# One transfer for the first group of x, one slot without a Newton half, and identity products in TensorE's waits

**Trace summary.** The page is one execution under the profiler, slowest core; times in us unless marked ns, Lnnn a source line. Parts: engine busy times, 40 slices in busy tenths (PEclk is TensorE's granted clock), DMA queues, the critical chain, the costliest instruction groups (busy, mean ns, idle before and its releaser), DMA issues.

```text
span 910.5 us, 40301 instructions
## 1 busy us (share of the span) xinstructions
PE 810.9 (89%) x16957; PEld 685.0 (75%) x16957; DVE 575.9 (63%) x3478; ACT 368.7 (40%) x2000; POOL 86.9 (10%) x201
## 2 busy tenths in 40 slices
PE   5899999989899899898998998998998989988976
PEld 4577667778788787787777887887877877777765
DVE  3442525446767767767667777677677677776654
ACT  3565756443434334334334334343343343343322
POOL 3212204110000000000000000000000000000000
PEclk6688999985555555555555555555555555555555
DMA  6200000000000000000000000000000000000000
GB/s 147 57 1 1 0 1 1 1 1 3 4 6 7 3 6 6 3 6 6 4 6 4 6 6 4 6 6 3 6 7 3 6 6 4 6 4 6 6 4 8
DMA packets 7452, 8.51 MB, mean 9 GB/s; under 512 B 1343, under 2 KB 6557, under 8 KB 7271
## 3 DMA queue, kind: packets, MB, share of 16 engines
q1 hardware_dynamic: 6897, 5.66, 2.8%
q10 hardware_dynamic: 118, 0.26, 0.1%
q0 software_dynamic: 256, 0.01, 0.0%
HBM read 4.62 MB, written 1.31 MB: 7 GB/s over the span
## 4 chain that ended last, share of the span: by engine, by line
PE 82%; ACT 7%; DVE 6%; issue 3%; DMA 1%; POOL 0%; POOLq 0%
PE ps L1401 42%; PE ps L1407 11%; PE ps L1242 8%; PE ps L1301 6%; DVE h_hi L432 3%; PE ps L1316 3%; ACT addend L808 3%; PE ps L1415 3%; PE ps L1224 1%; PE ps L1231 1%; DMA x_sb<-in_x 1%; PE ps L1212 1%; PE ps L1160 1%; PE ps L1174 1%; PE ps L1176 1%
## 5 line engine op out<-in xcount | busy, mean ns | idle before, releaser
L1401 PE MATMUL ps<-h_hi,w_first 128*128 128x8 f16 x2552 | 267.4, 170 | 64.6 <-DVE h_hi L432 64.5
L1401 PEld LDWEIGHTS ps<-h_hi,w_first 128*128 128x128 f16 x2552 | 220.1, 104 | 117.5 <-DVE h_hi L432 117.5
L1401 PE MATMUL ps<-h_hi,w_rest 128*128 128x8 f16 x5104 | 276.7, 168 | 0.0
L1401 PEld LDWEIGHTS ps<-h_hi,w_rest 128*128 128x128 bf16 x5104 | 240.8, 105 | 0.1
L798 ACT ACTIVATE tanh_r<-ps 128x16 f32<-128x16 f32 x320 | 58.6, 183 | 260.5 <-PE ps L1407 260.5
L1407 PE MATMUL ps<-h_lo,w_first 128*128 128x8 f16 x2560 | 160.1, 168 | 0.1
L1401 PE MATMUL ps<-rh_hi,w_first 128*128 128x8 f16 x1276 | 136.6, 173 | 12.0 <-DVE rh_hi L1067 1.0
L1401 PEld LDWEIGHTS ps<-rh_hi,w_first 128*128 128x128 f16 x1276 | 109.6, 104 | 39.0 <-DVE rh_hi L1067 1.3
L1401 PE MATMUL ps<-rh_hi,w_rest 128*128 128x8 f16 x2552 | 138.6, 168 | 0.0
L432 DVE TENSOR_TENSOR_SCAN h_hi<-coef,addend 128x32 f16<-128x32 f32 x320 | 73.1, 229 | 85.1 <-ACT addend L808 85.1
L1401 PEld LDWEIGHTS ps<-rh_hi,w_rest 128*128 128x128 bf16 x2552 | 121.8, 105 | 0.0
(11 more groups left out here) (204 smaller groups left out, 1361.7 us busy)
## 6 DMA issues: line engine op xcount, KB each, us to landing
x_sb<-in_x SPq DMA_DIRECT2D x3, 500.0 KB
out<-res SPq DMA_DIRECT2D x20, 64.0 KB, 2.0
W_sb<-in_L_tok_W SPq DMA_DIRECT2D x1, 606.0 KB
W_sb<-in_L_tok_W SPq DMA_DIRECT2D x1, 384.0 KB
wnat<-in_L_ffn_Wwr SPq DMA_DIRECT2D x1, 256.0 KB, 4.7
wnat<-in_L_ffn_Wwz SPq DMA_DIRECT2D x1, 256.0 KB, 10.7
wnat<-in_L_ffn_Ww SPq DMA_DIRECT2D x1, 256.0 KB, 9.6
x_sb<-in_x SPq DMA_DIRECT2D x1, 250.0 KB
```

Source lines behind the costliest of these rows:

```text
L1401: mm(gate(c, j, g, m), w[:, m * 128:(m + 1) * 128], state[:, k * NB:(k + 1) * NB], start=False, stop=False, skip_group_check=True)
```

**Starting point.**

- median of 3 runs: 910.74 us
- the profiled execution's own time: 912.27 us
- its span, first to last instruction: 910.5 us
- TensorE busy: 810.9 us, 89%
- VectorE / ScalarE / GpSimd busy: 575.9 / 368.7 / 86.9 us
- mean granted TensorE clock: 0.585 of full speed

**Task.**

```
fr    = rfft(patches); feats = [abs(fr), angle(fr)]           # 101 + 101 numbers per patch
h     = gelu(feats @ W1 + b1) @ W2 + b2                       # 202 -> 808 -> 128
A_bar = (I + dt/2 A) @ inv(I - dt/2 A); B_bar = dt inv(...) B # 32x32, dt a mean of log_dt
s_t   = tanh(A_bar s_{t-1} + B_bar layernorm(h)_t)            # 320 steps
h     = h + (s C^T + layernorm(h) D) W_out^T + b_out
g_t   = gated recurrence over layernorm(h), 256 wide          # 320 steps
out   = h + sigmoid(g Wo^T + bo)
```

**Patch.** SyncE's queue brings group 0 of x in one transfer (`load(0)`), and ScalarE's queue starts with log_dt. VectorE takes the even and odd parts ahead of the log_dt arithmetic. `dtcol` is copied after the patches, from bank 3 instead of 5. WARM goes from 26 to 52. In TensorE's opening stand groups of 6 or 12 further identity products (`busy`), each into a bank that is free there. Slot (1, 0, 0) is left out like (1, 1, 0), so each Newton half from number 25 on stands one slot later, the last one in (5, 2, 0) instead of (5, 1, 2).

```
-WARM = 26
+WARM = 52
+BUSY = 6
...
-            if (n, m, slot) == (1, 1, 0):
+            if (n, m, slot) in ((1, 0, 0), (1, 1, 0)):
                 return True
...
-            sp.dma_start(x_sb[0:64, 0, :], x[0:NB // 2, 0:CP, :]).then_inc(x_in[0], 16)
+            load(0)
...
-            act.dma_start(x_sb[64:128, 0, :], x[NB // 2:NB, 0:CP, :]).then_inc(x_in[0], 16)
...
-            act.wait_ge(su_pe, 1)
-            a.activation(dtcol[:], bank(5)[:, 0:1], ACT.Copy, scale=1.0 / DM).then_inc(su_act, 1)
             for h in range(2):
                 copy_patches(0, h)
+            act.wait_ge(su_pe, 1)
+            a.activation(dtcol[:], bank(3)[:, 0:1], ACT.Copy, scale=1.0 / DM).then_inc(su_act, 1)
...
+            even_odd(dve, v, 0)
             dve.wait_ge(su_act, 1)
             v.tensor_scalar(dtrow[:], dtrow[:], 1e-4, 1.0, ALU.max, ALU.min).then_inc(su_dve, 1)
             dve.wait_ge(su_dve, 1)
             v.reduce_sum(dtsum[:], dtrow[:], AX).then_inc(su_dve, 1)
-            even_odd(dve, v, 0)
...
+            def busy(count, b):
+                for _ in range(count):
+                    tr(bank(b)[:, 0:128], ident[:], ident[:])
+
             pe.wait_ge(consts, 1)
-            for _ in range(WARM):
-                tr(bank(6)[:, 0:128], ident[:], ident[:])
+            busy(WARM, 6)
+            transposes(0, 0)
+            transposes(0, 1)
+            busy(BUSY, 6)
             pe.wait_ge(su_dve, 2)
             pe.wait_ge(consts, 16)
-            mm(bank(5)[:, 0:1], ones_row[:], dtsum[:], start=True, stop=True).then_inc(su_pe, 1)
-            transposes(0, 0)
+            mm(bank(3)[:, 0:1], ones_row[:], dtsum[:], start=True, stop=True).then_inc(su_pe, 1)
             pe.wait_ge(su_act, 2)
-            transposes(0, 1)
             spectra(0, 0)
...
             spectra(0, 1)
+            busy(2 * BUSY, 0)
...
+            busy(BUSY, 0)
             newton(1)
             tr(bank(5)[:, 0:128], Wout_sb[:], ident[:]).then_inc(su_pe, 1)
+            busy(BUSY, 0)
             newton(2)
             transposes(1, 0)
             for i in range(3, 6):
+                busy(BUSY, 4)
                 newton(i)
...
             for i in range(6, EARLY):
+                if i == 6:
+                    pe.wait_ge(im_read, 2)
+                busy(2 * BUSY, 7)
                 newton(i)
+            busy(BUSY, 7)
             pe.wait_ge(su_act, 6)
```

More of the change, by code:

```diff
@@ L424, in even_odd @@
             xs = x_sb[:, g, :].rearrange("p (s n) -> p s n", s=NS)
-            eng.wait_ge(x_in[g], 16 if g else 32)
+            eng.wait_ge(x_in[g], 16)
             ops.tensor_copy(even[:, g, :, 0:KP + 1:KP], xs[:, :, 0:KP + 1:KP])
@@ L1276, in serial @@
                     i = SLOTS[n, m, slot]
-                    if n % 2 and (m, slot) == (0, 0):
+                    if n % 2 and (n, m, slot) == min(key for key in SLOTS if key[0] == n):
                         pe.wait_ge(re_read, min(n + 3, 2 * NP))
```

**Forecast.** Up to 33.57 us the date x lands was taken to bound the opening, then TensorE at the low clock. -4.3 - 0.8 + 0.7 - 2.7 - 0.1 = -7.2 gave 903.5 us, range 899 to 909.5.

**After the run.** Run time went down by 0.84%.

The changed kernel takes 903.86 us (median of 4 runs, 902.64 to 903.97) against 911.18 (910.69 to 911.68) beside it: a ratio of 0.9916, 95% interval 0.9900 to 0.9932, so 7.3 us faster. Forecast were 7.2 us, to 903.5. The profiled execution took 903.81 us, its span is 901.7.

A forecast was written before the change was run, and what follows sets the result against it.

The forecast's parts named there:

- Part 1: Start: group 0 of x in one transfer lands at 8.0 instead of 12.28, group 1 at 12.3; 4.3 us gained.
- Parts 2, 3: Opening: 52 products leave TensorE warm for the transposes, 0.8 us gained; reordered small copies and reads cancel.
- Part 4: Products between the Newton halves fit waits, except those ahead of half 7 and the first `up`: 0.7 us lost.
- Part 5: First `up`s, 33.57 to 39.22 before, run at the high clock: 2.7 us gained, 0 if it is not high.
- Part 6: Slot (1, 0, 0) left empty: the 1.07 wait at the turn to group 1 goes, only 0.1 us gained.
- group 1's low stretch: Low clock near group 1's first piece, forecast to be still there; no gain counted.
- swapped copies: Later Newton halves swap one copy against two at each slot; costed at nothing, bounded either way by 1.07 us.
- Part 2: Start: 52 identity products end at 9.2, before transposes due at 9.4, which then run warm; 0.8 us gained.
- Rival A: The clock holds in group 1: 4.0 us more gained, 899.5 us; chance 0.13.
- Rival B: The clock falls within the opening, in the waits the products leave: 3.1 us gained, 907.6 us; chance 0.22.
- Rival C: x lands no sooner, bytes limiting it; added products run at the low clock: 4.0 us slower, 914.7; chance 0.08.
- Rival D: No transposes raise the clock, so identity products stay slow: 4.4 us slower, 915.1 us; chance 0.02.

The follow-up runs named there:

- e4: The changed kernel with a Newton half in slot (1, 0, 0) again: 903.61 us, ratio 0.9909 to the kernel before.
- e1: The kernel before with group 0 of x in one transfer and nothing else changed: 905.00 us, ratio 0.9930 to the kernel before.
- e2: The changed kernel with group 0 of x in two halves again, one on each queue: 908.29 us, ratio 0.9960 to the kernel before.
- f3: The changed kernel without the 12 products ahead of Newton half 7 and the six before the first `up`: 900.53 us, ratio 0.9874 to the kernel before.
- g1: The changed kernel with f2's and f3's edits together and `WARM = 40`: 898.57 us, ratio 0.9849 to the kernel before.
- g4: g1 with 22 products instead of 12 ahead of Newton half 6 and three instead of none ahead of half 7: 896.97 us, ratio 0.9853 to the kernel before.
- f2: The changed kernel with 20 more identity products ahead of the `down`s of piece (1, 0): 899.13 us, ratio 0.9860 to the kernel before.
- e3: The changed kernel with the 52 first products and none of the later groups (`BUSY = 0`): 902.78 us, ratio 0.9920 to the kernel before.
- g3: g1 without the products between the Newton halves (`BUSY = 0`): 900.82 us, ratio 0.9888 to the kernel before.
- after: The changed kernel as first measured and profiled: 903.86 us, ratio 0.9916 to the kernel before.
- f1: The changed kernel run again unaltered, on another series' chip: 902.91 us, ratio 0.9904 to the kernel before.
- f4: The kernel before with group 0 of x in one transfer and no identity products at all: 907.76 us, ratio 0.9950 to the kernel before.

**Why the prediction was right.**

The total came out at 7.3 against 7.2, and every term that the sum priced has its sign and nearly its size in the trace. Read between the two profiled executions, from the opening to the end of the tokens:

| term | forecast | measured | read from |
|---|---|---|---|
| x lands sooner (Part 1) | -4.3 | -4.59 | first even 12.28, 7.69 |
| transposes warm (Parts 2, 3) | -0.8 | -0.76 | first spectrum read 19.43, 14.08 |
| from there to half 6 | 0 | -0.33 | 12.53, 12.20 |
| exposed products (Part 4) | +0.7 | +0.97 | half 6 to `up` on the chain, 1.61, 2.58 |
| first `up`s warm (Part 5) | -2.7 | -2.82 | `up` 33.57 to 39.22, 28.86 to 31.69 |
| slot at the turn (Part 6) | -0.1 | -0.08 | first `down` of group 1, 62.11, 54.50 |
| group 1's low stretch | 0 | -1.21 | first to fifth `down`, 14.36, 13.15 |
| swapped copies (Part 6) | 0, ±1.07 | -0.71 | fifth `down` of group 1 to that of group 3, 39.51, 38.80 |

These come to -9.5, 2.3 more than the sum. The recurrence gave 0.9 back in this execution, spread over all its steps, and the median moved 7.3; on the second chip it was 9.3 (902.91 against 912.19), which is near what the terms add up to. Between the two profiled executions, for which the forecast was 905.1, it is 903.81, 1.3 us less. So that the medians agree to 0.1 is luck: the recurrence and the kernel before's own spread make up for what the terms missed. The two terms that I cost at nothing were mis-sized: the low stretch at group 1 became shorter, and the swapped copies gave 0.71 (e4). Part 6's 0.1 at the turn isn't the slot's: from the end of the third `up` to the first `down` of group 1 it is 22.81 in the changed kernel and in e1 and e4, which have the old slot.

What the sum has less right is which edit pays. It gave x 4.3 of the 7.2; by e1, x alone brings 7.0, and e4, all but the slot, 8.4 in the same series. To the first tanh it is 8.0 of 9.6 us by the traces. The faster transposes come with the old 26 products too, and of the 1.85 us net of Parts 4 and 5 (half 6 to the end of the third `up`, 7.26 to 5.41) e1 has 0.91 without any of the new products, since its clock rises at 30.6.

**Part 1** held, group 1 of x included: forecast 8.0 and 12.3, used at 7.69 and, without a wait for DMA, at 12.83. e2 shows that it is the one transfer in place of two, and the queues' rows that it has 8 engines where a half had 4. Two halves on one queue were not run, so the second queue's part is not told apart. The Trainium skill's page "DMA: Bandwidth & Descriptors" ("Why a DMA increments its semaphore by 16 and not by 1") gives the rule that fits, the largest number up to 16 that divides the slowest dimension of both sides: 8 engines for the group, 4 for a half. The trace agrees, with 7.7 and 4.1 busy.

**Part 2** held with a tight joint: the products end on the chain at 9.40 when the transposes are due at 9.03. In f3, where the clock rose at 7.6 instead of 5.5, the transposes started at 10.26, over 1 us later. 52 are too many by a dozen; g1 and g4 start with 40. What the text put down to the 52, the clock at the transposes, the old 26 would have given too (e1).

**Rival A** failed for the reason given against it, the wait for VectorE's rows; with that filled (f2) it came true: 899.1, where its working gave 899.5. **Rival B** happens when the products between the halves are missing (e3, g3), but costs some 2 us and not 4, since the low stretch lies mostly beside other engines; and it happened in f2 with the products in place, for 3.4 us. **Rival C** was wrong in its arithmetic: its condition, built in e2, gives 908.3 and not 914.7, since a handful of transposes and products brings the clock back. **Rival D** is refuted: in 1.65 to 9.40 TensorE has transposes alone, and 52 in 7.75 us can't be had at the early spacing of 0.213, which makes 11.1. On "Part 4: PE-mode transpose" of the Trainium skill's page "TensorE: Matmul & The Clock Gate", which has it that transposes don't bring the higher clock, the trace disagrees.

What stays open: why the clock falls on one date and not 10 us later. It changed at 4.6 to 7.6 us in kernels with the same first products, and with the same list in the opening it held in three profiles (after, e4, f1) and fell in f2. So the products don't rule a fall out; the profiles show one execution each.

**What to carry to other kernels.**

Before splitting a transfer over two queues, look at when each half lands: two halves of four batches arrived one after the other, and one transfer of eight was there when the first half had been. Fill the longest waits of a dense stretch first: 20 products in one wait of 2.50 us gave 3.8 us, all those of the opening behind the first ones 2.2 (g1 against g3) or nothing that the times show (e3), and the products that nothing hides cost 0.08 us each (1.47 for 18). Ask first whether the work behind is bound by the clock: in the recurrence it isn't, and there the same trick in seven of 20 chunks lost 80 us (978.79, a single run, against 898.57).

**What was not expected of the hardware.**

- Where the clock stays high the time was steadier, not only shorter, though no run shows that the one causes the other: the kernel before ranges over 908.3 to 918.4 us in 17 runs of the second series, the changed one over 902.4 to 904.0 in six, g4 over 896.6 to 897.4 in five.
- A clock of 0.50 costs an `up` a factor of 1.9 (1.39 against 0.73), and a step of the recurrence, with products of 8 columns, 2% (2.20 against 2.16).
- The granted clock is shown as 1.00 before its first change is recorded; in f4 that covers 43 us, in which only the instructions' lengths show the low level.
- The same recurrence takes 712.7 to 715.1 us from execution to execution, the difference spread over all steps; that is a third of the change's whole gain.
